# A graph layer with experts: a narrower gather ring near its end, W1's loads and low parts reordered, the last pair's bias on TensorE

**Trace summary.** One profiled execution on the slowest core, in us unless ns is written; L12 is line 12 of the kernel. 1 busy time (PEld: TensorE's weight loads), 2 busy tenths in 40 slices (PEclk: granted clock), 3 DMA queues, 4 the chain that ended last, 5 costly groups with the idle time before them and its releaser, 6 DMA issues.

```text
span 823.3 us, 14679 instructions
## 1 busy us (share of the span) xinstructions
PE 728.5 (88%) x5102; PEld 675.8 (82%) x5102; DVE 544.3 (66%) x1418; ACT 255.1 (31%) x702; POOL 517.2 (63%) x535
## 2 busy tenths in 40 slices
PE   1799999889999999999999999764599999999960
PEld 0699999778999999999999999753478888888850
DVE  5776666643756667675756756349787777777757
ACT  5711111111233333333233322533144433344420
POOL 1477777777777777777777777860255555555520
PEclk9999999977999999999999999955599999999985
DMA  9557445333334343445434356631022222222277
GB/s 282 181 176 220 130 130 124 103 106 103 109 112 119 111 118 111 118 116 167 113 111 118 109 156 217 193 110 63 26 65 78 71 77 72 75 73 77 74 234 271
DMA packets 63036, 103.29 MB, mean 125 GB/s; under 512 B 15226, under 2 KB 43855, under 8 KB 62836
## 3 DMA queue, kind: packets, MB, share of 16 engines
q0 software_dynamic: 24192, 66.09, 27.4%
q1 hardware_dynamic: 35186, 32.45, 12.5%
q10 hardware_dynamic: 3586, 3.80, 1.4%
HBM read 85.21 MB, written 17.09 MB: 124 GB/s over the span
## 4 chain that ended last, share of the span: by engine, by line
PE 73%; POOL 8%; DVE 6%; issue 4%; SPq 2%; DMA 2%; ACT 0%; DVEq 0%; POOLq 0%
PE bank L453 17%; PE bank L1340 16%; PE bank L570 10%; POOL e_w L440 8%; PE bank L559 4%; PE bank L1408 3%; PE bank L1401 3%; PE bank L487 3%; PE bank L472 3%; PE bank L497 2%; PE bank L500 2%; SPq L1541 2%; PE bank L592 2%; PE bank L478 2%; PE bank L604 1%
## 5 line engine op out<-in xcount | busy, mean ns | idle before, releaser
L440 POOL DMA_INDIRECT e_w<-xn_rows,c_src x392 | 381.0, 972 | 143.7 <-issue 116.7
L453 PEld LDWEIGHTS bank<-spare,e_w 128*128 128x128 f32 x1568 | 194.4, 198 | 19.8 <-issue 15.2
L453 PE MATMUL bank<-spare,e_w 128*128 128x64 f32 x1568 | 193.8, 279 | 14.2 <-DMA e_w<-xn_rows,c_src 13.0
L1360 POOL DMA_INDIRECT aggT<-xn_rows,from_row x56 | 58.8, 1049 | 97.7 <-PE bank L1422 52.0
L643 DVE TENSOR_TENSOR aggT<-aggT,bank 128x128 f32 x98 | 27.8, 284 | 122.4 <-PE bank L453 80.8
L1340 PE MATMUL bank<-xT_parts,aggT_parts 128*128 x224 | 84.5, 388 | 4.9 <-DVE aggT_parts L1470 4.9
L1441 ACT ACTIVATE aggT<-bank,e_b 128x128 f32<-128x128 f32 x224 | 61.0, 384 | 87.3 <-PE bank L1408 87.2
L1366 POOL DMA_INDIRECT expert_results<-aggT,to_row x56 | 55.5, 991 | 40.4 <-DVE aggT L1481 32.6
L1340 PE MATMUL bank<-mix_w_parts,aggT_parts 128*128 x224 | 74.4, 343 | 0.0
L1468 DVE CAST aggT_parts<-aggT 128x256 fp32r<-128x256 f32 (+1 forms) x112 | 41.4, 369 | 32.5 <-ACT aggT L1441 29.7
L570 PE MATMUL bank<-xT,mix_w 128*128 128x128 f32 x400 | 62.1, 278 | 0.0
(11 more groups left out here) (232 smaller groups left out, 1326.0 us busy)
## 6 DMA issues: line engine op xcount, KB each, us to landing
e_w<-xn_rows,c_src POOLq DMA_INDIRECT x392, 2.8
q_w<-in_L_ffn_W SPq DMA_DIRECT2D x4, 1024.0 KB, 6.3
e_w<-in_L_ffn_W SPq DMA_DIRECT2D x4, 1024.0 KB, 5.7
xn_rows<-e_w SPq DMA_DIRECT2D x5, 640.0 KB, 5.0
q_w<-xn_rows SPq DMA_DIRECT2D x25, 128.0 KB, 2.2
xn_rows<-q_w SPq DMA_DIRECT2D x25, 128.0 KB, 2.0
xres<-in_x SPq DMA_DIRECT2D x4, 640.0 KB, 9.2
e_w<-expert_results SPq DMA_DIRECT2D x5, 512.0 KB, 6.9
```

Of the source, the lines that this page charges most:

```text
L440: pool.indirect_dma_start(out=ring[c % RING], out_offset=None, in_=xn_rows[:, :], in_offset=bass.IndirectOffsetOnAxis(ap=c_src[:, c:c + 1] ...
L453: ins = pe.matmul(win(g)[:, m * WIN:(m + 1) * WIN], ring[s][:, m * P:(m + 1) * P], onehot[:, g % HOTS, j, :], start=(j == 0 and m == 0), s ...
L1360: pool.indirect_dma_start(out=xg[:, b, :], out_offset=None, in_=xn2_rows[:, :], in_offset=bass.IndirectOffsetOnAxis(ap=from_row[:, 2 * i + ...
```

**Timings so far.**

| | before |
|---|---|
| median of 3 runs | 826.36 us (825.41 to 826.51) |
| the profiled execution | 825.09 us, its span 823.3 us |
| TensorE busy | 728.5 us, 88% |
| VectorE busy | 544.3 us, 66% |
| GpSimd busy | 517.2 us, 63% |
| ScalarE busy | 255.1 us, 31% |
| granted TensorE clock, mean | 0.933 |
| chain that ended last | TensorE 73%, GpSimd 8%, VectorE 6%, issue 4% |

**Task.**

```python
xn = _layernorm(x, axis=-1)
x = x + gnn(xn, src, dst, edge_weight) + mix(xn)
x = x + ffn(_layernorm(x, axis=-1))

# gnn: weighted messages gathered by source, summed by destination, then an MLP
agg = segment_sum(edge_weight[:, None] * x[edge_src], edge_dst, num_segments=N)
h = relu(((1 + eps) * x + agg) @ w1 + b1) @ w2 + b2

# mix: linear attention with 8 heads, layernorm, a two-layer MLP on [x, msg], layernorm, residual

# ffn: 8 experts (256 -> 512 -> 256, gelu), the best 2 per node
probs = softmax(x @ gate_w + gate_b); top2_vals, top2_idx = top_k(probs, 2)
out = sum over the two experts of weight * (gelu(x @ W1[e] + b1[e]) @ W2[e] + b2[e])
```

**Modification.**

- The ring has eight places up to group 87 and four (places 0 to 3) from group 88 on. A gather waits for the products of the latest earlier group in its place.
- W1's pieces 0 and 2, in places 4 to 7, are loaded when the last group in those places is done; pieces 1 and 3 are loaded behind the last group. Before, three pieces were loaded behind groups 91, 93 and 95 and one behind the last. The store of tile 21 now precedes the late loads.
- GpSimd makes three low parts, not four, the third of them in four instructions; VectorE makes four, two of them ahead of expert step 0 where it made one. ScalarE takes one top part fewer before the router and one more in it.
- For the last step's pair, TensorE adds the bias by a product with a row of ones, and ScalarE copies the sum out of PSUM.
- The combine's first piece of four tiles becomes two of two.

```diff
--- before.py
+++ after.py
@@ -127,6 +127,9 @@
     eb2 = e_b2[:, :]
     halves = lambda t: t.rearrange("p (h n) -> p h n", h=KH)
 
+    NARROW = GROUPS - 10
+    place_of = [g % (RING // CH) if g < NARROW else g % (RING // CH // 2) for g in range(GROUPS)]
+    earlier = [[o for o in range(g) if place_of[o] == place_of[g]] for g in range(GROUPS)]
     ring = [early[:, s * D:(s + 1) * D] for s in range(RING)]
     xs = early[:, 0:NT * D].rearrange("p (t d) -> p t d", d=D)
     r_int = q_w2[:, 0:2 * EG].bitcast(I32).rearrange("p (a e) -> p a e", a=2)
@@ -435,20 +438,20 @@
         for c in range(NCH):
             if c < NT:
                 pool.wait_ge(S["xs_T"], c + 1)
-            if c >= RING and c % CH == 0:
-                pool.wait_ge(S["win_ready"], (c - RING) // CH + 1)
-            pool.indirect_dma_start(out=ring[c % RING], out_offset=None, in_=xn_rows[:, :],
-                                    in_offset=bass.IndirectOffsetOnAxis(ap=c_src[:, c:c + 1], axis=0)).then_inc(gath_done[c // CH % (RING // CH)], 16)
+            g = c // CH
+            if earlier[g] and c % CH == 0:
+                pool.wait_ge(S["win_ready"], earlier[g][-1] + 1)
+            pool.indirect_dma_start(out=ring[place_of[g] * CH + c % CH], out_offset=None, in_=xn_rows[:, :],
+                                    in_offset=bass.IndirectOffsetOnAxis(ap=c_src[:, c:c + 1], axis=0)).then_inc(gath_done[place_of[g]], 16)
 
     def pe_group(pe, g):
         if g >= WINS:
             pe.wait_ge(S["win_added"], g - WINS + 1)
         pe.wait_ge(S["onehots"], g + 1)
         for j in range(CH):
-            c = g * CH + j
-            s = c % RING
+            s = place_of[g] * CH + j
             if j == 0:
-                pe.wait_ge(gath_done[s // CH], 16 * CH * (c // RING + 1))
+                pe.wait_ge(gath_done[place_of[g]], 16 * CH * (len(earlier[g]) + 1))
             for m in range(KH):
                 ins = pe.matmul(win(g)[:, m * WIN:(m + 1) * WIN], ring[s][:, m * P:(m + 1) * P], onehot[:, g % HOTS, j, :],
                                 start=(j == 0 and m == 0), stop=(j == CH - 1), skip_group_check=True)
@@ -872,7 +875,6 @@
             for t in full[i]:
                 roots(t)
         take_top(act, 2)
-        take_top(act, 3)
         relu(NT - 2)
         relu(NT - 1)
         for t in TAIL:
@@ -1088,12 +1090,12 @@
     W1_PIECES = [(k, slice(h * half, (h + 1) * half)) for k, h in ((1, 0), (0, 1), (1, 1), (0, 0))]
     part_w1 = lambda k, s: (e_w1[:, k, s], top_w1[k][:, s], low_w1[k][:, s])
     part_w2 = lambda c: (e_w2[:, c, :], top_w2[c], low_w2[c])
-    splits = [part_w2(0), part_w1(*W1_PIECES[1]), part_w1(*W1_PIECES[0]), part_w1(*W1_PIECES[2]), part_w1(*W1_PIECES[3]), part_w2(1), part_w2(2)]
-    POOL_LOWS, LOW_PIECES = 4, 4
+    splits = [part_w2(0), part_w1(*W1_PIECES[0]), part_w1(*W1_PIECES[2]), part_w1(*W1_PIECES[1]), part_w1(*W1_PIECES[3]), part_w2(1), part_w2(2)]
+    POOL_LOWS, LOW_PIECES = 3, 4
     w1_loaded = [sem(f"w1_loaded{n}") for n in range(4)]
     w2_loaded = [sem(f"w2_loaded{c}") for c in range(HC)]
     b1_loaded, b2_loaded = sem("b1_loaded"), sem("b2_loaded")
-    whole_loaded = [w2_loaded[0], w1_loaded[1], w1_loaded[0], w1_loaded[2], w1_loaded[3], w2_loaded[1], w2_loaded[2]]
+    whole_loaded = [w2_loaded[0], w1_loaded[0], w1_loaded[2], w1_loaded[1], w1_loaded[3], w2_loaded[1], w2_loaded[2]]
     n2_stored = [sem(f"n2_stored{b}") for b in range(3)]
 
     def take_top(act, n):
@@ -1105,14 +1107,14 @@
     def take_low(eng, n):
         whole, top, low = splits[n]
         eng.wait_ge(S["top_taken"], n + 1)
-        if n < POOL_LOWS:
+        if n < POOL_LOWS - 1:
             eng.tensor_tensor(low.bitcast(F32R), whole, top, ALU.subtract).then_inc(S["low_by_pool"], 1)
             return
         step_ = whole.shape[1] // LOW_PIECES
         for h in range(LOW_PIECES):
             cut_ = slice(h * step_, (h + 1) * step_)
             ins = eng.tensor_tensor(low[:, cut_].bitcast(F32R), whole[:, cut_], top[:, cut_], ALU.subtract)
-        ins.then_inc(S["low_by_dve"], 1)
+        ins.then_inc(S["low_by_pool" if n < POOL_LOWS else "low_by_dve"], 1)
 
     xg_loaded = [sem(f"xg_loaded{b}") for b in range(2)]
     y_stored = [sem(f"y_stored{b}") for b in range(2)]
@@ -1142,12 +1144,12 @@
         sp.wait_ge(S["mT_ready"], NT)
         load_w2(1)
         load_w2(2)
-        for t in range(NT - 5, TAIL[0] - 1):
+        last_in = lambda places: max(g for g in range(GROUPS) if place_of[g] in places)
+        load_w1(0, last_in((4, 5)) + 1)
+        load_w1(2, last_in((6, 7)) + 1)
+        for t in range(NT - 5, TAIL[0]):
             store(t)
-        load_w1(1, GROUPS - 6)
-        load_w1(0, GROUPS - 4)
-        load_w1(2, GROUPS - 2)
-        store(TAIL[0] - 1)
+        load_w1(1, GROUPS)
         load_w1(3, GROUPS)
         for t in TAIL:
             store(t)
@@ -1282,7 +1284,7 @@
     def act_router(act):
         act.activation(sd2[:, 0:1], epsln[:, :], ACT.Exp)
         act.wait_ge(S["agg_ready"], 1)
-        for n in range(4, len(splits)):
+        for n in range(3, len(splits)):
             take_top(act, n)
         act.wait_ge(S["soft"], 1)
         act.activation(soft[:, :, :], soft[:, :, :], ACT.Exp)
@@ -1398,6 +1400,9 @@
                     for c in range(SPLIT):
                         rows_ = slice(c * P, (c + 1) * P)
                         split_product(pe, bank[6 + b][:, 0:D], heT_top[:, b, rows_], heT_low[:, b, rows_], top_w2[c], low_w2[c], ds(e * D, D), c == 0, False)
+                    if i - 3 == STEPS - 1:
+                        pe.wait_ge(b2_loaded, 16)
+                        pe.matmul(bank[6 + b][:, 0:D], ones[0:1, :], e_b2[0:1, ds(e * D, D)], start=False, stop=False)
                     ins = pe.matmul(bank[6 + b][:, 0:D], heT[:, b, SPLIT * P:HE], e_w2[:, SPLIT, ds(e * D, D)], start=False, stop=True)
                     ins.then_inc(S["ye_ready"], 1)
             load_experts(mybir.EngineType.PE, e_of, i)
@@ -1444,6 +1449,11 @@
                 for b in range(2):
                     act.wait_ge(S["xg_T"], i * 2 + b + 1)
                     act.activation(xgT[:, b, :], bank[b][:, 0:D], ACT.Copy).then_inc(S["xgT_ready"], 1)
+            if i - 3 == STEPS - 1:
+                for b in range(2):
+                    act.wait_ge(y_stored[b], (STEPS - 1) * 16)
+                    act.wait_ge(S["ye_ready"], (STEPS - 1) * 2 + b + 1)
+                    act.activation(ye[:, b, :], bank[6 + b][:, 0:D], ACT.Copy).then_inc(S["y_ready"], 1)
 
         act.wait_ge(S["rows_ready"], 1)
         act.wait_ge(b1_loaded, 16)
@@ -1471,7 +1481,7 @@
 
         def step(i):
             load_experts(mybir.EngineType.DVE, e_of, i)
-            if busy(i, 3):
+            if busy(i, 3) and i - 3 < STEPS - 1:
                 for b in range(2):
                     e = e_of[(i - 3) * 2 + b]
 
@@ -1495,6 +1505,7 @@
         dve.wait_ge(S["rows_ready"], 3)
         dve.wait_ge(b2_loaded, 16)
         dve.wait_ge(S["rows_asked"], 1)
+        take_low(dve, len(splits) - 4)
         take_low(dve, len(splits) - 3)
         step(0)
         take_low(dve, len(splits) - 2)
@@ -1506,7 +1517,7 @@
             step(i)
 
 
-    PIECES = [4, 4, 4, 4, 4, 2, 2]
+    PIECES = [2, 2, 4, 4, 4, 4, 2, 2]
     assert sum(PIECES) == NT - 1
     piece_at = [sum(PIECES[:n]) for n in range(len(PIECES))]
     first_home = NE * HE // D
```

**After the run.** The edit hardly moved the run time (-0.44%).

| | before | after |
|---|---|---|
| median | 826.43 us (825.41 to 827.03, 4 runs) | 822.19 us (821.35 to 822.47, 4 runs) |
| ratio after / before | | 0.9956, 95% interval 0.9939 to 0.9973 |
| the profiled execution's span | 823.3 us | 820.5 us |
| GpSimd busy | 517.2 us | 513.2 us |
| granted TensorE clock, mean | 0.933 | 0.936 |

The change took 4.24 us off the median and 2.8 us off the span of the profiled executions. So the size is not settled.

A forecast was written before the change was run, and what follows sets the result against it. The prediction took the kernel, where the change acts, as one chain from GpSimd's gathers to the combine. Its terms, -4.06 - 0.7 + 2.5 - 0.5, gave about -2.8 us, hence 823.6 us, range 820.3 to 826.0.

The forecast's parts named there:

- The main cause: VectorE's first of the last three normalisations, held until GpSimd's low parts end, finishes earlier with three parts: minus 4.06 us.
- The give-back: Before expert step 0, VectorE makes two low parts instead of one: plus 2.5 us.
- The last gathers' data: At the last gathers, whose data came 3.8 us after issue, the W1 loads move away: an estimated minus 0.7 us.
- the cut: On GpSimd after the gathers, three low parts, the third in four instructions, are through near 543.4 us: within minus 4.06.
- The end: In the combine, transfers set the last load; VectorE's last bias is off that chain, smaller first pieces give minus 0.5 us.
- The ring: At the last gathers, four places hold 20 us of gathers, so no stall was expected from the narrow ring.
- The rival: TensorE over four groups behind at group 92, GpSimd stalls some 6 us, end near 829.5 us; slower had chance 0.08.

The follow-up runs named there:

- the second trace of the same kernel: The kernel after, unchanged, timed again in a later session on another chip: 825.66 us against 826.86 for the kernel before, ratio 0.9989.

**Why the prediction was right, and where it missed.**

The prediction was a sum of -2.8 us, 823.6 us. Measured were 822.19 against 826.43, and -2.80 us between the two profiled spans. That the last number fits so well is partly luck: two of its terms brought nothing that can be shown, and 0.74 us of the measured difference are a term that was not in it.

**The main cause, foreseen.** The prediction said that VectorE's first late normalisation was held by GpSimd's low parts and would end about 4 us earlier with the fourth one gone. That is the cause of the gain. Before, the normalisation took 4.47 us from 543.46 on and ended behind GpSimd's 547.79; after, it ended at 543.82, behind GpSimd's 543.66. In the kernel before, with nothing changed but that the fourth part waits for the normalisations, it took 0.42 us and the kernel 822.09 us against 826.03. With only the low parts redistributed, and ring, loads and end as before, the kernel took 822.32 us against 826.03. The Trainium skill, "SBUF — State Buffer", section "Who interferes with whom", says that a `tensor_scalar` of VectorE in a two-port mode contends with GpSimd for a port pair, as does an operation with two SBUF inputs when GpSimd's instruction reads SBUF, that whichever issues first has the pair for its whole instruction while the other blocks, and that a reduce never contends. The traces agree in which operations were held (the normalisation 4.47 and 3.02 us, a two-input operation 1.75 us) and which not (the reduce, 0.19 us); the mode that the normalisation ran in stands in no trace.

**The give-back, right.** A second low part on VectorE ahead of expert step 0 was priced at 2.5 us. From the cast of the row list to the first transpose it is 7.22 us after and 4.81 before: 2.41.

**The last gathers' data: the step that failed.** The prediction gave 0.7 us to the W1 loads' leaving the gathers, on top of 4.06 us for the low part; the two together measured 4.19. The data came 1.85 us earlier (1.96 us behind the last gather, not 3.81), and it brought nothing: the normalisation started 2.66 us earlier and was then 3.02 us long, until GpSimd was through. GpSimd's three parts follow the last gather without a break, and so the normalisation ended 14.58 us behind that gather. In two more traces it started 1.0 and 1.2 us later behind the gather and still ended at 14.59 and 14.58. With the third part moved away, gather to normalisation was 11.98 us, so the earlier data are a gain only in a kernel that frees VectorE first.

**Half right: the cut.** The prediction had GpSimd through near 543.4 us with its third low part cut in four. It was (543.66), but the normalisation was not 0.41 us long behind it: it began 2.05 us after GpSimd's third part and crossed the borders between that part's four instructions, 1.22 us apart, without getting in. With the part in one piece the stage was 0.43 us shorter. Here, with the next GpSimd instruction already standing behind each one, cutting did not let VectorE in.

**The end: not shown.** The 0.5 us from the last bias and the smaller first piece cannot be told from nothing: with both put back the kernel took 825.79 us, against 825.66 for the kernel after in the same session. From the first load of results to the end, traces with the old end took 35.95 to 37.14 us and with the new one 35.63 to 37.43. VectorE's first weighting began 6.9 us behind that load instead of 11.4, but the last load still landed 11.65 us after its issue (11.59 before). That the transfers set the end holds for these two traces and two more; in the other four the chain closes with some 6 us of VectorE's weighting behind a load of 13.7 to 14.5 us, and from the first load to the end it is 36.7 to 37.4 us instead of 35.6 to 36.6.

**The ring, right.** The prediction expected no stall from four places instead of eight. None came: each of the last gathers stands 0.30 us behind the one before, also from group 92 on. The rival, a stall of 6 us, did not happen.

**What the sum lacked.** TensorE's clock. In expert step 0 the products went from 0.63 us to 0.39 at 592.92, after nine of twelve; in the trace before all twelve were slow. From the first transpose to the results that is 197.90 us against 198.64. It is no property of the change: the second trace of the same kernel has 198.64, others 200.3, where the granted clock fell to 0.50 once more between two early steps. The repeatable terms are -4.19 and +2.41, thus -1.8 us; the medians differed by 4.24 us in the first timing (4 runs each) and by 1.2 in the second (12 and 23 runs). That the hold cost time and that its going brings some is shown by the first timing and by the two kernels that remove it in other ways (822.32 and 822.09 us against 826.03). How much the whole change is worth, 1.2, 1.8 or 4 us, stays open, and so does why the two timings differ by 3 us.

**What to carry to other kernels.**

An instruction ten times as long as its twins, with no wait named, may be a held one: look which engine's instruction ends just ahead of it, and move that instruction to make sure. Work that GpSimd does "for nothing" in SBUF belongs where VectorE reads PSUM, reduces or idles. One wait that moved it gave back 1.55 us beside the router, moving it to VectorE gave back 2.41; the medians of the two kernels (822.09 and 822.32 us) do not tell them apart. And an earlier arrival is worth only what the next wait leaves of it.

**What the runs showed of the hardware.**

- GpSimd's hold on VectorE lasts over back-to-back GpSimd instructions: four of 1.25 us held one normalisation, which began during the second of them, for 3.02 us, and in two more traces for 1.79 and 2.05 us. An operation of VectorE that reads PSUM and one SBUF tensor ran at its usual 0.48 us meanwhile.
- With the low parts alone moved, and so no hold, TensorE had a pause of only 0.98 us before its last transposes, not 5.04 (before) or 3.47 us (after). It then ran them at a granted clock of 0.87 (545 to 549 us) instead of 0.50 (before, 549 to 553 us) or 0.51 (after, 545 to 549 us), and the stretch from the normalisation to the row list was 34.73 us instead of 35.97 and 35.93. In the two kernels whose low part waits for the normalisations and so runs beside the router, that stretch was 1.55 and 1.75 us longer.
- With a load of 1 MB issued beside the last gathers (at 526.10 us before) their data came 3.7 to 4.1 us behind the last gather's end in three traces; without it they came 1.9 to 2.0 us behind in five. The gathers were issued at the same pace. The narrower ring or the other order of the loads was not tried alone.
- The same idle time of some 2 us between two expert steps was followed by a fall of the granted clock to 0.50 in four of eight traces and by none in the others. From the first scatter to the next step's it was 8.33 to 8.44 us with the fall and 6.87 to 6.92 without. The Trainium skill, "TensorE: Matmul & The Clock Gate", section "What's actually happening", says that the point of a transition depends on where the work falls in a window that runs freely. This case does not contradict it: two traces of the kernel after show no fall, and one whose program differs at its very end alone does. But no run here set that position on purpose.
